# Five banks for the transposed scores of attention's last units, and two banks for the first projection

**Trace summary.** One profiled execution on the slowest core, in us unless ns is written; L12 is line 12 of the kernel. 1 busy time (PEld: TensorE's weight loads), 2 busy tenths in 40 slices (PEclk: granted clock), 3 DMA queues, 4 the chain that ended last, 5 costly groups with the idle time before them and its releaser, 6 DMA issues.

```text
span 1875.3 us, 36579 instructions
## 1 busy us (share of the span) xinstructions
PE 1713.9 (91%) x14364; PEld 786.0 (42%) x14364; DVE 1627.2 (87%) x2052; ACT 1373.8 (73%) x2523; POOL 488.3 (26%) x560
## 2 busy tenths in 40 slices
PE   6786999999999999999999999999999954499994
PEld 3452333333333333333333333333333343388984
DVE  7868899999999999999999999999998367387883
ACT  4550488888888888888888888888888732266561
POOL 3532113211223311122100000100000037366665
PEclk8996699999999999999999999999999976699997
DMA  4548012362252344225323111500000033699994
GB/s 157 164 139 149 19 58 77 108 148 76 82 115 82 117 90 132 76 81 115 114 77 64 30 30 36 90 23 17 13 13 11 16 122 117 228 266 282 263 256 46
DMA packets 130358, 192.18 MB, mean 102 GB/s; under 512 B 21702, under 2 KB 98060, under 8 KB 125708
## 3 DMA queue, kind: packets, MB, share of 16 engines
q1 hardware_dynamic: 113708, 168.75, 32.3%
q0 software_dynamic: 16480, 21.11, 5.8%
HBM read 91.53 MB, written 93.29 MB: 99 GB/s over the span
## 4 chain that ended last, share of the span: by engine, by line
PE 78%; DVE 7%; ACT 4%; POOL 3%; issue 3%; DMA 3%; SPq 1%; POOLq 0%; DVEq 0%; ACTq 0%
PE ps L772 30%; PE ps L750 24%; PE ps L737 12%; PE ps L883 8%; DVE small L1300 2%; POOL out L1712 2%; POOL sorted_rows L1694 2%; DMA out<-xs,t 1%; ACT t L1054 1%; DVE parts L1221 1%; ACT t L1034 1%; PE ps L903 1%; PE ps L687 1%; PE ps L661 1%; DMA q<-q_parts 1%
## 5 line engine op out<-in xcount | busy, mean ns | idle before, releaser
L1300 DVE TENSOR_REDUCE small<-ps 128x2 f32<-128x1024 f32 x1024 | 1248.6, 1225 | 43.3 <-PE ps L737 38.8
L1054 ACT ACTIVATE t<-ps 128x512 f32<-128x512 f32 x1024 | 555.4, 595 | 90.1 <-PE ps L750 73.5
L1054 ACT ACTIVATE prob<-ps 128x512 f32<-128x512 f32 x1024 | 556.5, 597 | 80.3 <-PE ps L750 63.8
L750 PE MATMUL ps<-q,k 50*128 50x512 f32 x2048 | 533.7, 499 | 2.0 <-DMA q<-mrows 2.0
L737 PE MATMUL ps<-k,q 48*128 48x512 f32 x2048 | 443.0, 413 | 20.8 <-DVE small L1300 13.1
L750 PEld LDWEIGHTS ps<-q,k 50*128 50x128 f32 x2048 | 208.8, 184 | 431.3 <-ACT t L1054 199.0
L772 PE MATMUL ps<-t,vall 128*17 128x256 f32 x4096 | 323.2, 387 | 8.7 <-ACT t L1034 8.7
L772 PE MATMUL ps<-prob,vall 128*17 128x256 f32 x4096 | 322.2, 387 | 0.6 <-ACT prob L1054 0.6
L737 PEld LDWEIGHTS ps<-k,q 48*128 48x128 f32 x2048 | 210.6, 192 | 40.4 <-DVE small L1300 31.5
L1616 POOL CAST mparts<-small 128x8 fp32r<-128x8 f32 x64 | 10.5, 192 | 746.6 <-DVE small L1307 746.6
L1712 POOL DMA_INDIRECT out<-xs,t x92 | 148.7, 1617 | 106.6 <-DVE xs L1527 48.8
(11 more groups left out here) (188 smaller groups left out, 1465.3 us busy)
## 6 DMA issues: line engine op xcount, KB each, us to landing
sorted_rows<-pad_row SPq DMA_DIRECT2D x72, 520.0 KB, 6.9
wx<-w_parts SPq DMA_DIRECT2D x23, 1538.0 KB
k<-k_parts SPq DMA_DIRECT2D x48, 256.0 KB, 9.6
q<-q_parts SPq DMA_DIRECT2D x192, 64.0 KB, 2.8
hs<-sorted_rows SPq DMA_DIRECT2D x23, 520.0 KB, 10.1
q_parts<-parts SPq DMA_DIRECT2D x16, 512.0 KB, 6.6
k_parts<-parts SPq DMA_DIRECT2D x16, 512.0 KB, 7.3
raw<-w SPq DMA_DIRECT2D x24, 256.0 KB
```

Source lines behind the costliest of these rows:

```text
L750: mm(bank_of(i, j), k6[h, n // CHUNKS % 2, r, k * P:(k + 1) * P], q6[h, n % 3, r, :], start=True, stop=True).then_inc(st_mm[j], 1)
L1054: nc.scalar.activation(prob[k % 2][:, 2 * r + j, :], bank_of(i, j), ACT.Exp, scale=HD ** -0.5).then_inc(exp_done, 1)
L1300: v.tensor_reduce(mx[n % 2][:, t, r, :, kb], pair_of(i), AX.X, ALU.max).then_inc(max_done, 1)
```

**Timings so far.**

- time, median of 3 runs: 1871.77 us (1870.42 to 1876.72)
- the profiled execution: 1877.15 us, span 1875.3 us
- TensorE, VectorE, ScalarE busy, share of the span: 91%, 87%, 73%
- last maximum of scores ends, last products with the values end: about 1445.8 us, about 1500.6 us
- TensorE and ScalarE busy, 1450 to 1460 us: 10.00 and 6.40 of 10 us
- TensorE and ScalarE busy, 1480 to 1490 us: 10.00 and 9.51 of 10 us

**Reference program.**

```python
qkv = jnp.einsum('bsh,oh->bso', xn, W_qkv) + b_qkv
qkv = qkv.reshape(B, S, 3, NH, HD).transpose(2, 0, 3, 1, 4)
q, k, v = (qkv[0], qkv[1], qkv[2])
scores = jnp.einsum('bhqd,bhkd->bhqk', q, k) / jnp.sqrt(jnp.asarray(HD, x.dtype))
probs = jax.nn.softmax(scores, axis=-1)
ctx = jnp.einsum('bhqk,bhkd->bhqd', probs, v)
ctx = ctx.transpose(0, 2, 1, 3).reshape(B, S, H)
out = jnp.einsum('bsh,oh->bso', ctx, W_out) + b_out
...
x = x + ga * _L0_attn_ref(h, ...)
h = _layernorm(x, axis=-1) * (1 + cb) + sb
x = x + gb * _L0_ffn_ref(h, ...)
```

**Change tried.** The ring of transposed scores takes in banks 2 and 3 from unit `WIDE_AT = NF - 37` on, once the last maximum is done, and each fill uses the bank that was used longest ago. The products run three units behind instead of two from there. The copy of the accumulators of the step before the last comes one unit later. `project_first` of both batches uses banks 0 and 1, and the second batch waits until VectorE has read the first batch's rows (`proj_read`). The later chunks keep the banks they had.

```diff
-        def proj_bank(c):
-
-            return 4 if c else 0
+        def proj_bank(c, b):
+
+            return 4 + 2 * b if c else 0
...
+        WIDE_AT = NF - AHEAD + 3
+        bank_at, before_at, last_of = [], [], {}
+        for at, (user, nth) in enumerate(narrow):
+            ring = (ST_AT, ST_AT + 1, ST_AT + 2) + ((2, 3) if user == ST and nth >= 2 * WIDE_AT else ())
+            bank = min(ring, key=lambda n: last_of.get(n, -1))
+            bank_at.append(bank)
+            before_at.append(last_of.get(bank, -1))
+            last_of[bank] = at
...
-            return ps[:, ST_AT + at_narrow[ST, 2 * i + j] % 3, :]
+            return ps[:, bank_at[at_narrow[ST, 2 * i + j]], :]
...
-                at = at_narrow[fill] - 3
+                at = before_at[at_narrow[fill]]
+                if bank_at[at_narrow[fill]] < ST_AT and at < 0:
+                    pe.wait_ge(max_done, NF)
...
+                if b == 1 and t == 0:
+                    pe.wait_ge(proj_read, 1)
                 for k in range(KC):
-                    last = mm(ps[:, proj_bank(0) + 2 * b + t // 2, (t % 2) * H:(t % 2 + 1) * H],
+                    last = mm(ps[:, t // 2, (t % 2) * H:(t % 2 + 1) * H],
...
-                if i >= 2:
+                if 2 <= i < WIDE_AT:
                     pv(i - 2)
+                elif i > WIDE_AT:
+                    pv(i - 3)
...
+            pv(NF - 3)
             pv(NF - 2)
             pv(NF - 1)
...
-                if i % FILLS == 1 and n > 0:
+                if i % FILLS == (2 if n + 1 == STEPS else 1) and n > 0:
                     acc_copy(n - 1)
...
-                    last = v.tensor_tensor(xt, xt, ps[:, proj_bank(c) + 2 * b + u, :].rearrange("p (t f) -> p t f", f=H),
+                    last = v.tensor_tensor(xt, xt, ps[:, proj_bank(c, b) + u, :].rearrange("p (t f) -> p t f", f=H),
```

More of the change, by code:

```diff
@@ L302, in bank_of @@
         def bank_of(i, j):
-            return ps[:, ST_AT + at_narrow[ST, 2 * i + j] % 3, :]
+            return ps[:, bank_at[at_narrow[ST, 2 * i + j]], :]
         MROWS = 2 * PARTS * PAIRS * TILES
         def mt_of(n):
-            return ps[0:MROWS, ST_AT + at_narrow[TOP, n] % 3, 0:P]
+            return ps[0:MROWS, bank_at[at_narrow[TOP, n]], 0:P]
         cols_in = sem("cols_in")
@@ L821, in project_out @@
                             at = c * CHUNK + t * P
-                            last = mm(ps[:, proj_bank(c) + 2 * b + t // 2, (t % 2) * H:(t % 2 + 1) * H],
+                            last = mm(ps[:, proj_bank(c, b) + t // 2, (t % 2) * H:(t % 2 + 1) * H],
                                       ctx_t[:, b, k, at:at + P], wog[:, b, k, :],
```

**After the run.** New time over old: 1.0034, so close to no change.

The changed kernel takes 1879.5 us (median of 9 runs, 1876.6 to 1882.25), the kernel before 1874.98 us over as many (1870.42 to 1879.54; the three runs that the prediction started from had a median of 1871.77). The ratio is 1.0034, 95% interval 1.0022 to 1.0045, which is 4 to 8 us on 1875 us; the two medians alone differ by 4.5 us, near the lower end of that.

A forecast was written before the change was run, and what follows sets the result against it. It took TensorE as the limit up to the last projection and ScalarE's exponentials behind it. From 1871.8 us, 2.7 for the later projection and 3.0 for the half clock gave 1877.5 us, range 1872.8 to 1880.8.

The forecast's parts named there:

- the wait: At the second batch's first projection, TensorE arrives some 2 us early and idles about 6 us until VectorE's addition ends.
- the clock: Behind the idle of about 6 us, TensorE gets half the clock for some 6 us, about 3 us more.
- the step that the exponentials behind the last projection are the limit: Behind the last projection, ScalarE's exponentials limit at about 1.12 us a unit, with no slack to win time back.
- the starting point of the sum: The whole kernel's time before the change, taken as 1871.8 us, to which the forecast's losses were added.
- the sum's +5.7 us for attention: Attention's end comes later by 2.7 us for the delayed projection and 3.0 us for the clock.
- the later start: The second batch's first projection starts 3.5 us later, of which 0.8 come back over the remaining pairs: +2.7 us.

**Why the prediction was right about the wait and wrong in its sum.**

The main cause: the second batch's first projection must wait for two banks until VectorE has added the first batch's rows. TensorE idles 6.16 us there and then works at half clock, which costs about another 3.5 us. In what follows, the stretch is the time from the start of the last scores to the start of the last products with the values; the first chunk's eight projections lie in it, and the fifth is the second batch's first. With the second batch's projections moved eight units later, and all else of the change kept, the kernel takes 0.9977 (0.9967 to 0.9987) of the time before instead of 1.0034, and the stretch is 50.5 us instead of 60.3, with 55.4 before. With the shared banks and their wait as the only change, the kernel takes 1.0039 (1.0024 to 1.0054) and the stretch 60.7 us. So in the changed kernel the wait and its clock cost about 9.8 us, and the rest of the change gives about 4.9 back.

- Right: the wait. The prediction put TensorE some 2 us early at the fifth projection and about 6 us idle there, since VectorE's addition stands behind a reciprocal that needs the moved sums. Measured: 2.31 us early at the fourth projection, 6.16 us idle, the addition ended 24.5 us after the last scores (24.4 before), and the fifth projection began 4.03 us later than before in the stretch (3.5 were expected). About 0.8 us were to come back over the second batch's projections: 9.86 us before less 9.11 with them moved away from the wait, 0.75 us at full clock.
- Right: the clock. About 3 us were expected from a fall seen elsewhere in the trace after a like idle. Measured: the granted clock went from 1.00 to 0.50 during the wait and came back some eight us after it; the fifth to the eighth projection took 12.65 us against 9.11 undisturbed, 3.54 us. With the wait filled by matmuls of the projection's own form the clock stayed at 1.00 and they took 9.01 us. The Trainium skill, in "TensorE: Matmul & The Clock Gate", section "HAM oscillation — how this bites in real kernels", tells of work behind a wait that starts cold at half clock; the trace agrees, with 2.08 us for a projection behind the wait and 1.13 us for the same one undisturbed.
- Failed: the step that the exponentials behind the last projection are the limit, at about 1.12 us a unit, and have no slack, so that nothing could be won there. That put a term at nothing which measured 1.97 us: the part from the eighth projection to the last products takes 23.06 us instead of 25.03, and two units 1.98 us instead of 2.23. The exponentials ran back to back in the trace before, but ScalarE can do them faster, as the changed kernel shows; by two further runs what held them was the exchange with TensorE. With the second batch's projections moved away from the wait, the ring of five banks without the later products took 2.22 us for two units, where TensorE's products waited for the exponentials, and the later products without the wider ring 2.75 us, where TensorE waited for a bank; only both together give 1.98.
- Failed in size: the starting point of the sum. 1877.5 us was counted from a median of three runs, 1871.77 us; over nine runs the kernel before takes 1874.98 us, 3.2 us more. Against that the predicted time is only 2.5 us more, while the loss measured is 4.5 us by the medians and 6.4 us by the ratio of 1.0034 (4 to 8 us).
- In part luck: the sum's +5.7 us for attention stands close to the 4.85 us measured in the stretch only because two errors go against each other. The clock and the later start cost about 1 us more than put (3.54 against 3.0, and 4.03 - 0.75 = 3.28 against 2.7), and the part behind the last projection gave the 2 us that were not expected.

**What to carry to other kernels.**

When a buffer is shared to free room for another, follow the chain that gives it back to its first cause: here two banks hung on an addition that was queued behind a reciprocal, eight small DMAs and a copy. From the copy to the end of the addition that chain took 8.46 us, as in the kernel before (8.45), and since the change also put the copy one unit later, the 2 us that TensorE had won did not bring it forward. If the consumer is that late, move the work that needs the buffer: with the same projections eight units later the kernel took 0.9977 of the time before. And an engine that looks busy back to back may still be paced by a ring between two engines. Here widening the ring and shifting the consumer had to go together: with the projections out of the way, the stretch was 50.5 us with both, 55.1 with the wider ring alone and 59.9 with the later products alone, against 55.4 before.

**What was not expected of the hardware.**

Keeping TensorE busy did not always keep its clock. With the wait filled by 26 repeats of the transposed scores (50 rows by 512 columns) TensorE was busy in the trace up to the fifth projection, with only its weight loads pausing for the last 0.63 us, and the granted clock fell to 0.50 before 1464 us, while the last repeats still ran (0.92 on average from 1462 to 1464), and stayed there until after 1470. With repeats of the projection (128 rows by 256 columns) in the same place it stayed at 1.00 throughout. The two fillings differ in rows, columns and number type (float32r and float32 in the kernel's code). And with the shared banks alone, where the idle was 3.85 us, the clock fell only when TensorE was at work again: 0.98 from 1464 to 1466, with the projection starting at 1465.46, and 0.50 from 1466 to 1468. What in the work decides this, no run here shows.
